# Moving the stores of one chunk's weight sums, three ternary passes and a small mean in an eight-core attention and ternary-FFN kernel

## What was changed

On SyncE the four stores of position 6 (chunk 6 of group 1) move ahead of the first two x2 loads and the four down loads. On ScalarE the ternary passes 45, 46 and 47 each go behind one more silu, and the copy `k_out(3, 3)` goes ahead of the store of pass 47. On VectorE `mean_sum(1)`, the sum for the mean of the down weights, goes behind `gate_times_up(0, 4, 2)` and the two LN operations after it.

```diff
@@ SyncE
             gu_load(15)
+            t_store(6)
             x2_load(0)
             x2_load(1)
             for i in range(4):
                 dt_load(i)
-            t_store(6)
             t_store(7)
@@ ScalarE
             stage_load(95)
+            silu(1, 5, 3)
             ternary_pass(45)
             k_out(3, 2)
-            silu(1, 5, 3)
             ternary_store(45)
+            silu(1, 6, 0)
             ternary_pass(46)
-            silu(1, 6, 0)
+            silu(1, 6, 1)
             ternary_store(46)
-            silu(1, 6, 1)
+            silu(1, 6, 2)
             ternary_pass(47)
-            silu(1, 6, 2)
+            k_out(3, 3)
             ternary_store(47)
-            k_out(3, 3)
             silu(1, 6, 3)
@@ VectorE
             ln2_stats(14)
-            mean_sum(1)
             gate_times_up(0, 4, 2)
             ln2_scale(13)
             ln2_out(12)
+            mean_sum(1)
             gate_times_up(0, 4, 3)
```

## What the kernel has to compute

```python
def layer(x):                                  # x: [8, 2048, 1024]
    x = x + attn(layernorm(x))
    return x + ffn(layernorm(x))

def attn(x):                                   # top-32 sparse attention, one head
    q, k, v = lin(x, Wq, bq), lin(x, Wk, bk), lin(x, Wv, bv)
    scores = q @ k.T / sqrt(E)
    keep the 32 largest of each row, softmax over them
    return lin(attn @ v, Wo, bo)

def ffn(x):                                    # BitNet: ternary weights, int8-like activations
    gate = silu(act_quant(x) @ tern(w_gate).T)     # [.., 4096]
    up = act_quant(x) @ tern(w_up).T
    return act_quant(gate * up) @ tern(w_down).T   # tern: round(w / mean|w|) clipped to -1..1
```

## The kernel as it stood

| what | value |
|---|---|
| median of 3 runs | 1141.36 us (1136.24 to 1165.61) |
| profiled execution's own time | 1137.94 us |
| its span, slowest core (7) | 1136.4 us |
| spans of the cores | 1115.2 to 1136.4 us |
| PE busy | 1074.1 us (95%) |
| DVE busy | 741.0 us (65%) |
| ACT busy | 630.3 us (55%) |
| POOL busy | 378.5 us (33%) |
| chain that ended last | PE 63%, DMA 12%, issue 7%, POOL 5%, DVE 5%, SPq 4% |
| granted TensorE clock, core 7 | 0.986 |

### One profiled run, no edit

One profiled execution on the slowest core, in us unless ns is written; L12 is line 12 of the kernel. 1 busy time (PEld: TensorE's weight loads), 2 busy tenths in 40 slices (PEclk: granted clock), 3 DMA queues, 4 the chain that ended last, 5 costly groups with the idle time before them and its releaser, 6 DMA issues.

```text
span 1136.4 us, 17622 instructions; the slowest of 8 cores (1115.2 to 1136.4 us)
## 1 busy us (share of the span) xinstructions
PE 1074.1 (95%) x5608; PEld 503.7 (44%) x5608; DVE 741.0 (65%) x1045; ACT 630.3 (55%) x671; POOL 378.5 (33%) x307
## 2 busy tenths in 40 slices
PE   5897999999999999998799999997999999999998
PEld 2553444444444445543344444443444444444443
DVE  3558936799849898456866766560566765667642
ACT  1375999767657669835769645511444524544300
POOL 0360111466545411055755766159900000000000
PEclk9898999999999999999999999999999999999999
DMA  9999787778887888879756596749745388440753
GB/s 280 326 230 263 255 269 260 252 257 268 260 262 251 291 277 264 272 232 314 228 188 230 167 316 231 232 158 224 211 146 160 102 173 216 149 131 5 166 127 112
DMA packets 114186, 248.66 MB, mean 219 GB/s; under 512 B 57648, under 2 KB 57648, under 8 KB 101808
## 3 DMA queue, kind: packets, MB, share of 16 engines
q1 hardware_dynamic: 92784, 126.90, 38.4%
q0 software_dynamic: 13968, 82.89, 23.4%
q10 hardware_dynamic: 7344, 37.75, 10.3%
HBM read 201.41 MB, written 37.75 MB: 210 GB/s over the span
## 4 chain that ended last, share of the span: by engine, by line
PE 63%; DMA 12%; issue 7%; POOL 5%; DVE 5%; SPq 4%; ACT 3%; ACTq 0%; DVEq 0%; POOLq 0%
PE psA L1178 9%; PE psC L1178 8%; PE psC L1114 7%; PE psA L1259 6%; PE psC L1259 6%; PE psA L1041 5%; PE psA L1146 5%; PE psA L1134 4%; PE psA L1014 4%; DMA scr_w<-wt 3%; PE psA L1078 2%; PE psA L1052 2%; SPq L686 2%; POOL stg L419 2%; DMA stg<-wg_r 2%
## 5 line engine op out<-in xcount | busy, mean ns | idle before, releaser
L1134 PE MATMUL psA<-wt,qx 128*128 128x512 fp8e4 x512 | 122.0, 381 | 6.8 <-DMA wt<-scr_tu 4.1
L1146 PE MATMUL psA<-wt,qx 128*128 128x512 fp8e4 x512 | 121.6, 380 | 6.4 <-DVE h L2457 6.4
L1041 PE MATMUL psA<-xn_fm,qx 128*128 128x512 bf16 x512 | 116.2, 385 | 10.7 <-ACT S_sb L1654 7.2
L455 POOL TENSOR_TENSOR wt<-wt 128x1024 fp8e4<-128x1024 fp8e4 (+1 forms) x28 | 69.2, 2490 | 101.3 <-DMA scr_w<-wt 61.8
L1661 ACT ACTIVATE stg<-stg 128x2048 f32<-128x2048 f32 x48 | 91.5, 1907 | 13.0 <-DMA stg<-wg_r 12.0
L2457 DVE SCALAR_TENSOR_TENSOR h<-psA,sclu,sg 128x512 f32<-128x512 f32 x64 | 47.8, 749 | 58.5 <-PE psA L1146 34.0
L419 POOL TENSOR_SCALAR stg<-stg,wm,wnm 128x2048 f32<-128x2048 f32 x36 | 74.4, 2067 | 33.8 <-DMA stg<-wd_r 11.0
L1041 PEld LDWEIGHTS psA<-xn_fm,qx 128*128 128x128 bf16 x512 | 50.1, 99 | 71.8 <-issue 15.9
L1146 PEld LDWEIGHTS psA<-wt,qx 128*128 128x128 bf16 x512 | 49.8, 98 | 67.6 <-issue 9.8
L1134 PEld LDWEIGHTS psA<-wt,qx 128*128 128x128 bf16 x512 | 49.3, 98 | 65.0 <-issue 9.9
L1756 ACT ACTIVATE sg<-psA,sclg 128x512 f32<-128x512 f32 x64 | 43.2, 682 | 56.9 <-PE psA L1134 50.9
(11 more groups left out here) (212 smaller groups left out, 2015.2 us busy)
## 6 DMA issues: line engine op xcount, KB each, us to landing
stg<-wg_r POOLq DMA_DIRECT2D x32, 1024.0 KB, 8.3
stg<-wu_r POOLq DMA_DIRECT2D x32, 1024.0 KB, 7.5
stg<-wd_r ACTq DMA_DIRECT2D x29, 1024.0 KB, 9.9
wt<-scr_tg SPq DMA_DIRECT2D x32, 512.0 KB, 7.1
wt<-scr_w SPq DMA_DIRECT2D x32, 512.0 KB, 4.3
xs<-x SPq DMA_DIRECT2D x16, 512.0 KB, 17.0
x2r<-x SPq DMA_DIRECT2D x16, 512.0 KB, 7.3
scr_x<-x2r SPq DMA_DIRECT2D x16, 512.0 KB, 6.7
```

Of the source, the lines that this page charges most:

```text
L455: op = e.tensor_tensor(out=ring(k)[:, a:z], in0=x[:, a:z], in1=y[:, a:z], op=ALU.subtract, saturate=False)
L1041: mm = e.matmul(ps[:, kk * 512:(kk + 1) * 512], qx[:, t, jc, :], xn_fm[:, jc, ks:ks + 512], start=(jc == 0), stop=(jc == NE - 1))
L1134: mm = e.matmul(psA[cc % 2][:, 0:512], qx[:, c, ic, :], gt[i][:, ic * 512:(ic + 1) * 512], start=(ic == 0), stop=(ic == NE - 1))
L1146: mm = e.matmul(psA[cc % 2][:, 512:1024], qx[:, c, ic, :], ut[i][:, ic * 512:(ic + 1) * 512], start=(ic == 0), stop=(ic == NE - 1))
```

## A guess before measuring

The prediction took TensorE (95% busy) as the bound, so only its waits could be won: 6.8 + 2 + 0, about 8.5 us less on a median of 1141.4 us, giving 1133 us, range 1123 to 1143 us.

## Timing with the edit

New time over old: 0.9895, so faster.

The changed kernel took 1128.36 us (median, 1125.98 to 1129.97) beside 1143.91 us for the kernel before. The ratio is 0.9895, with a 95% interval of 0.9863 to 0.9927, so 12.0 us less (8.4 to 15.7). Some executions are slower without any change of the kernel (here the one of 1165.61 us), and all ratios leave these out; the medians, 15.6 us apart, do not.

What follows compares the result with a forecast made beforehand.

Steps and rivals of the forecast that it cites:

- The wait and the clock: At TensorE's first block product on psA: the 6.8 us residual-sum wait goes, and about 2 us of slow matmuls with it.
- The path to it: SyncE's queue: with position 6's stores earlier, the fourth x2 load goes out some 12 us earlier, before its psum is ready.
- the silus free TensorE about 1 us earlier and the down loads take it back: Ahead of the down product: moved silus free TensorE about 1 us earlier, but the 1.2 us down-load wait grows by that.
- the mean only shifts a 3.1 us wait by one product: Moving the mean's sum on VectorE shifts a 3.1 us TensorE wait by one product and gains nothing.
- The rival: Last ternary store later, down loads land 3 to 5 us later, HBM contention moves the wait; 1144 us, no own chance.

## Afterwards

### Why the prediction was right on the whole, and where a step missed

The 12.0 us have two causes of about the same size. The first is the place of four stores in SyncE's queue: moved alone they gained 5.3 us (1.5 to 9.0), and on top of the moved silus and mean about 7.4 us (12.0 less 4.6). The second is that TensorE's silus no longer stand behind the ternary passes: with the moved mean they gained 4.6 us alone (1.9 to 7.3), and on top of the stores about 6.7 us (12.0 less 5.3). The forecast had the first and put the second at nothing.

How the stores work: GpSimd's sums for the last weight chunk waited 34.9 us for the ring that these stores free. With the stores ahead of the x2 and down loads, SyncE began the transposes of h 15 us behind the start of the first down product in place of 31 us (means over the cores), and the x2 load behind them came 10 us earlier. VectorE adds that load to the down product of group 0's fourth tile, and this residual sum frees the psum bank of TensorE's next block product. TensorE's wait for it (up to 6.8 us) went to 0 on every core, and so did the slow matmuls behind it. The stretch from the first block product to the end went from 348.8 us to 339.8 us on the slowest core, and from 345.6 us to 340.2 us as a mean over the cores.

**The wait and the clock: right in kind, the size that of the slowest core.** The prediction took 6.8 us for the wait and 2 us for the matmuls at the lower granted clock, 8.8 us. In the slowest core's trace this came out: the stretch fell by 9.1 us, the granted clock had gone from 1.00 down to 0.50 in the wait and was still 0.50 behind it, and twelve matmuls took 1.9 us more there than at 1.00. The other cores had waited less (0.0 to 6.8 us, 3.8 us on average), and the mean over the cores fell by 5.4 us. With silus and mean moved but the stores left in place the wait stayed, 5.4 us on average, and the stretch was 348.5 us; with the stores alone moved it was 341.1 us.

**The path to it: incomplete.** The forecast named the late x2 load as what held the residual sum. It did hold it, but when that load alone was put ahead of four transposes the time stayed (ratio 0.9989, interval 0.9960 to 1.0019). On every core TensorE then waited 0.4 to 4.0 us for a ScalarE copy, which stood behind the last tile's transposes, late in the same queue; on the two slowest cores the load was still late as well (waits of 5.0 and 4.9 us). The gain needed the whole queue early.

**That the silus free TensorE about 1 us earlier and the down loads take it back: missed, too small.** Over the cores TensorE waited 2.1 us for silus in the 50 us ahead of the down product, and 0.0 with the silus moved; the 0.8 us of core 7 was among the smallest. The down loads took nothing back: TensorE waited 0.6 us for them on average before and 0.7 us after. And the forecast missed what the silus do together with the stores. Moved alone, the stores bring GpSimd's sums under VectorE's last clips, which took 2.8 to 4.8 us in place of mostly 1.34 us. The ternary passes came late, the silus behind them too, and TensorE's wait for silus rose to 4.6 us. The kernel then gained only 5.3 us (1.5 to 9.0). With the silus ahead of the passes, late passes hold no silu up: with stores and silus moved the second last clip still took 2.5 to 4.9 us on every core, but the wait for silus was 0.0, and the kernel gained 10.9 us (7.5 to 14.3). What was left with the whole change was a wait of up to 2.1 us for VectorE's gate-times-up product, on some cores. In those 50 us TensorE's busy time rose by 2.6 us where the silus came to the moved mean (47.3 to 49.9 us), and by 3.4 us where they came to the moved stores (45.3 to 48.7 us).

**That the mean only shifts a 3.1 us wait by one product: missed.** The wait became 1.3 to 1.8 us on five cores and 2.9 us on three, when the mean alone was moved, because the mean's two subtractions take 1.6 to 1.7 us beside GpSimd's sums and 0.16 us between them. In time that was 0.21% (0 to 0.41%) alone, and not resolved on top of the other two.

**The rival did not come.** Down loads later by 3 to 5 us would have shown as a longer wait for them; it was 1.0 us on the slowest core, where it had been 1.2 us, and 0.7 us on average, where it had been 0.6 us.

The forecast's terms add up to 8.8 us, written as about 8.5 us; 12.0 us was measured (8.4 to 15.7). That 1133 us came near the 1128.36 us is in part luck. Its one term was read from the core that waited longest, and the runs put the stores at 5.3 us alone and about 7.4 us on top of the rest; the silus and the mean, put at nothing, brought 4.6 to 6.7 us.

The Trainium skill, in "SBUF — State Buffer", section "SBUF: two separate sides", says that VectorE and GpSimd share a pair of ports under an exclusive lock: the one that comes second waits for the other's whole instruction. The traces agree: with the stores alone moved, a clip that began at 712.22 us ended at 716.59 us, 1.09 us behind GpSimd's last sum (706.92 + 8.58 = 715.50 us), near the 1.34 us that a clip takes alone. The same section limits this to VectorE's instructions in a two-port mode or with two SBUF inputs, and the gate-times-up product, with one input in PSUM, kept its 0.75 us beside the same sums (two took 1.43 us from 710.88 us on).

What stays open: how the 12 us divides to the last us. The shares above are differences of ratios that are each uncertain by some 3 to 5 us. The silus were never moved without the stores or the mean, nor apart from the copy `k_out(3, 3)`. Each stretch is from one trace per kernel, and the stretches ahead of the down product spread by several us over the cores of one trace. Whether the mean is worth 0 or 1 us in the whole change isn't settled.

### What to carry to other kernels

A queue that issues in program order passes one long wait on to all behind it: look for an engine that idles for tens of us on a store (here 34.9 us), and move the store ahead of loads whose data is needed later. Removing only the wait that the profile names may uncover the next item in the same late queue; move the head of the queue, not the item. Before an off-path engine is made earlier, see what will run beside it, and put work that TensorE waits for (here silus) ahead of work that may come late (here ternary passes).

### What the runs showed of the hardware

A VectorE subtraction of 128x1 f32 took 0.16 us by itself and 1.60 to 1.75 us beside GpSimd's sums of 128x1024, ten times as long; one ended 0.02 us behind the sum it ran beside. A clip of 128x2048 f32 took 1.34 us by itself and up to 4.87 us beside GpSimd's sums of 128x2048, which take 3.8 to 4.9 us each. What such a VectorE instruction loses is about the rest of the GpSimd instruction that is under way, whatever its own size: up to 3.5 us for the clip, and 1.4 to 1.6 us for the subtraction.

TensorE's granted clock was 1.00 (2.4 GHz) until 792 us in a wait that began at 788.74 us, 0.50 (1.2 GHz) from 794 to 799 us, past the wait's end at 795.52 us, and 1.00 again from 800 us. A wait of 6.8 us so cost 1.9 us more in slow matmuls.
